# The rotary attention stage of a two-layer hybrid kernel: one wide product for four query copies, and a new order of work on all engines

**Profiler page.** One profiled execution on the slowest core, in us unless ns is written; L12 is line 12 of the kernel. 1 busy time (PEld: TensorE's weight loads), 2 busy tenths in 40 slices (PEclk: granted clock), 3 DMA queues, 4 the chain that ended last, 5 costly groups with the idle time before them and its releaser, 6 DMA issues. The chain is left out here.

```text
span 4352.8 us, 156200 instructions
## 1 busy us (share of the span) xinstructions
PE 3647.0 (84%) x55151; PEld 2629.1 (60%) x55151; DVE 3195.5 (73%) x11829; ACT 2312.2 (53%) x6822; POOL 1662.3 (38%) x2412
## 2 busy tenths in 40 slices
PE   5759999999999956889898899988888876777776
PEld 4636666666666644666666666666666654444544
DVE  5855555555555574999999999999999995555556
ACT  1336666666666634666666666666666641233331
POOL 1216666666666731122222222222222223333333
PEclk9979999999999997999999999999999986889986
DMA  4000000000000003212222212222212211000001
GB/s 102 0 0 1 1 0 0 0 0 0 0 0 0 1 28 59 41 36 44 46 43 42 46 34 45 45 43 42 46 36 42 45 39 51 2 0 0 0 0 39
DMA packets 347775, 108.94 MB, mean 25 GB/s; under 512 B 291256, under 2 KB 335824, under 8 KB 347216
## 3 DMA queue, kind: packets, MB, share of 16 engines
q1 hardware_dynamic: 339232, 97.35, 10.9%
q10 hardware_dynamic: 7984, 4.00, 0.4%
HBM read 54.09 MB, written 47.19 MB: 23 GB/s over the span
## 5 line engine op out<-in xcount | busy, mean ns | idle before, releaser
L628 POOL TENSOR_SCALAR soft_probs<-soft_probs,soft_inv 128x128 f32<-128x128 f32 (+1 forms) x1024 | 763.3, 763 | 408.5 <-DVE soft_inv L670 408.5
L1286 ACT COPY delta_featT<-delta_ps_f 128x512 f32<-128x512 f32 x1024 | 580.5, 617 | 401.0 <-PE delta_ps_f L1401 400.4
L726 ACT ACTIVATE soft_probs<-soft_probs,soft_neg_max 128x128 f32<-128x128 f32 (+1 forms) x1024 | 452.3, 444 | 358.6 <-DVE soft_neg_max L686 358.6
L664 DVE COPY soft_probsT<-soft_ps_t 128x768 f32<-128x768 f32 x256 | 245.1, 958 | 496.3 <-PE soft_ps_t L804 496.3
L1401 PE MATMUL delta_ps_f<-const_ident,delta_feat_k 128*128 128x128 f32 x2048 | 426.1, 290 | 113.7 <-issue 64.2
L1125 DVE SCALAR_TENSOR_TENSOR delta_feat_q<-delta_y_q 128x256 f32<-128x256 f32 x1024 | 493.0, 481 | 26.9 <-ACT delta_y_k L1312 24.2
L1132 DVE TENSOR_TENSOR delta_feat_k<-delta_y_k 128x256 f32<-128x256 f32 x1024 | 426.5, 417 | 0.0
L1401 PE MATMUL delta_ps_f<-const_ident,delta_feat_q 128*128 128x128 f32 x2048 | 396.4, 275 | 4.8 <-issue 4.8
L1386 PE MATMUL delta_ps_j<-w_delta_qkvb,delta_hT 128*128 128x512 f32 x768 | 388.4, 614 | 0.5 <-ACT delta_hT L1303 0.5
L1224 DVE TENSOR_TENSOR delta_products<-delta_solved,delta_coeff 128x31 f32<-128x31 f32 (+15 forms) x992 | 379.6, 383 | 5.4
L1222 DVE TENSOR_TENSOR delta_solved<-delta_solved,delta_products 128x31 f32<-128x31 f32 (+15 forms) x992 | 363.4, 366 | 21.6 <-issue 13.1
(11 more groups left out here) (261 smaller groups left out, 8189.3 us busy)
## 6 DMA issues: line engine op xcount, KB each, us to landing
delta_lanes<-scratch_gram SPq DMA_DIRECT2D x64, 272.0 KB, 3.8
scratch_solved<-delta_solved SPq DMA_DIRECT2D x64, 256.0 KB, 3.2
delta_inverse<-scratch_solved SPq DMA_DIRECT2D x256, 64.0 KB, 2.3
scratch_gram<-delta_gram SPq DMA_DIRECT2D x128, 68.0 KB
scratch_gram<-delta_gram SPq DMA_DIRECT2D x256, 34.0 KB, 2.1
scratch_before<-residual SPq DMA_DIRECT2D x32, 128.0 KB, 1.8
residual<-scratch_before SPq DMA_DIRECT2D x8, 512.0 KB, 10.6
scratch_after<-residual SPq DMA_DIRECT2D x256, 16.0 KB, 1.5
```

The source lines that it names most:

```text
L628: pool.tensor_scalar(probs[w][:, i, cols], probs[w][:, i, cols], inv[w][:, i, j:j + 1], None, ALU.mult).then_inc(probs_ready, 1)
L726: mm = act.activation(probs[w][:, i, cols], probs[w][:, i, cols], ACT.Exp, scale=-1.0, bias=neg_max[w][:, i, j:j + 1], accum_out=sums[w][: ...
L1286: act.copy(featT[i][:, :, :].rearrange("p n (c s) -> p c n s", c=2)[:, :, :, 0:L], ps_f[i][:, :].rearrange("p (c n s) -> p c n s", c=2, s= ...
```

**Timings so far.**

| | before |
|---|---|
| median of three runs | 4355.89 us (4354.19 to 4356.24) |
| the profiled execution | 4354.6 us, span 4352.8 us |
| TensorE products (PE) busy | 3647.0 us, 84% |
| VectorE (DVE) busy | 3195.5 us, 73% |
| ScalarE (ACT) busy | 2312.2 us, 53% |
| GpSimd (POOL) busy | 1662.3 us, 38% |
| granted TensorE clock from 3800 to 3840 us | 0.91 |
| PE busy in those 40 us | 30.04 us |
| DVE busy in those 40 us | 23.65 us |

**Computes.**

```python
def _L1_attn_b_ref(x, Wq, Wk, Wv, Wo, Wg1, Wg2, ln_w, ln_b):
    q, k = jax.nn.silu(x @ Wq), jax.nn.silu(x @ Wk)
    v = x @ Wv
    q, k, v = (split(q), split(k), split(v))      # 16 heads of 8 channels
    q, k = _rope(q), _rope(k)
    energy = jnp.einsum('bhnd,bhmd->bhnm', q, k)
    energy = energy * jnp.tril(jnp.ones((n, n)))
    out = jnp.einsum('bhnm,bhmd->bhnd', energy, v)
    out = out.transpose(0, 2, 1, 3).reshape(b, n, EMBED)
    out = out * jax.nn.sigmoid(x @ Wg1 @ Wg2)
    mu = out.mean(axis=-1, keepdims=True)
    var = ((out - mu) ** 2).mean(axis=-1, keepdims=True)
    out = (out - mu) / jnp.sqrt(var + EPS) * ln_w + ln_b
    return out @ Wo
...
x = x + _L1_attn_b_ref(_layernorm(x, axis=-1), ...)
```

**Modification.** The four query copies are now the moving side of a single 512-column product for each head group, in place of four of 128 columns. The state's part of the values (`from_state`) becomes a group of 16 products ahead of block 1's values instead of being mixed in with them. The lists of TensorE, VectorE, ScalarE and GpSimd are reordered: on TensorE the state product and the first projection come ahead of the first scores, the transposes of item `s` come in the middle of the step, and the last values group follows the query and key transposes; ScalarE makes `q_own` before it copies out the second block's values; VectorE takes the statistics, the state and the first SiLU ahead of the first mask.

```diff
@@ -1546,12 +1546,12 @@
             def step(s, u, live):
+                if live(0):
+                    ln_rstd(pool, mv, spread[:, :], rstd[:, :], const["neg_half"][:, 0:TB], ln_done, rstd_done, s)
                 if live(1):
...
                     ln_rstd(pool, mv2, spread2[:, :], rstd2[:, :], const["neg_half"][:, 0:TB], ln2_done, rstd2_done, s - 3)
-                if live(0):
-                    ln_rstd(pool, mv, spread[:, :], rstd[:, :], const["neg_half"][:, 0:TB], ln_done, rstd_done, s)
                 if live(1):
...
@@ -1594,23 +1594,27 @@
             def step(s, u, live):
+                if live(0):
+                    ln_stats(dve, tiles(residual, s), stats, mv, ln_done, s)
+                if live(2):
+                    state(s - 2)
+                if live(1):
+                    queries_and_keys(s - 1, 0)
                 if live(2):
                     mask(s - 2, 0, 0)
-                    state(s - 2)
-                    mask(s - 2, 0, 1)
                 if live(3):
...
                 if live(2):
-                    mask(s - 2, 0, 2)
-                if live(1):
-                    queries_and_keys(s - 1, 0)
-                if live(2):
-                    mask(s - 2, 0, 3)
+                    for g in range(1, G):
+                        mask(s - 2, 0, g)
                 if live(3):
...
                 if live(0):
-                    ln_stats(dve, tiles(residual, s), stats, mv, ln_done, s)
+                    dve.wait_ge(rstd_done, count(s, 2))
+                    if begun(s - 1):
+                        dve.wait_ge(xt_turned, count(s - 1))
+                    ln_apply(dve, xn, tiles(residual, s), mv, rstd, xn_ready)
                 if live(1):
...
@@ -1624,11 +1628,6 @@
                     mask(s - 2, 1, 3)
-                if live(0):
-                    dve.wait_ge(rstd_done, count(s, 2))
-                    if begun(s - 1):
-                        dve.wait_ge(xt_turned, count(s - 1))
-                    ln_apply(dve, xn, tiles(residual, s), mv, rstd, xn_ready)
                 if live(3):
...
@@ -1677,21 +1676,21 @@
                     projected(s - 1, 1 - u, 1)
+                if live(0):
+                    act.wait_ge(xt_turned, count(s))
+                    if begun(s - 1):
+                        act.wait_ge(p_done, count(s - 1, TB))
+                    act.copy(xT[:, :], ps_m[:, 0:S]).then_inc(xt_ready, 1)
                 if live(3):
...
                                    scale=weight["rot_ln_w"][:, 0:1]).then_inc(yt_ready, 1)
+                if live(1):
+                    split_heads(s - 1, 1 - u)
                 if live(2):
                     outputs(s - 2, 1)
-                if live(1):
-                    split_heads(s - 1, 1 - u)
-                if live(0):
-                    act.wait_ge(xt_turned, count(s))
-                    if begun(s - 1):
-                        act.wait_ge(p_done, count(s - 1, TB))
-                    act.copy(xT[:, :], ps_m[:, 0:S]).then_inc(xt_ready, 1)
             pipelined(act, B, LAG, step)
...
@@ -1705,26 +1704,31 @@
                 at = slice(j * P, (j + 1) * P)
+                for g in range(G):
+                    rows = slice(PAD * g, PAD * (g + 1))
+                    mm = pe.matmul(ps_s[g][:, :], qkT[w][rows, 1, at], q_own[w][rows, :, at], start=True, stop=True,
+                                   tile_position=(PAD * g, 0))
+                mm.then_inc(s_done, 1)
+            def part(r, g):
+                return ps_o[PAD * r:PAD * (r + 1), g * P:(g + 1) * P]
+            def from_state(item, w):
+                pe.wait_ge(ot_ready, count(item, TB, 1))
+                pe.wait_ge(kv_ready, count(item))
+                for g in range(G):
+                    for r in range(PER):
+                        pe.matmul(part(r, g), kv[:, PER * g + r, :], qkT[w][:, 0, P:S], start=(g == 0), stop=False)
+            def values(item, w, j, g):
+                pe.wait_ge(sm_ready, count(item, UNITS, G * j + g + 1))
+                if g == 0 and j == 0 and begun(item - 1):
+                    pe.wait_ge(ot_ready, TB * item)
                 for r in range(PER):
-                    for g in range(G):
-                        rows = slice(PAD * g, PAD * (g + 1))
-                        mm = pe.matmul(ps_s[g][:, r * P:(r + 1) * P], qkT[w][rows, 1, at], q_own[w][rows, r, at], start=True, stop=True,
-                                       tile_position=(PAD * g, 0))
-                mm.then_inc(s_done, 1)
-            def values(item, w, j, g):
-                pe.wait_ge(sm_ready, count(item, UNITS, G * j + g + 1))
-                if g == 0 and (j == 1 or begun(item - 1)):
-                    pe.wait_ge(ot_ready, TB * item + j)
-                part = lambda r: ps_o[PAD * r:PAD * (r + 1), g * P:(g + 1) * P]
-                for r in range(PER):
-                    mm = pe.matmul(part(r), v_pad[w][:, j, PER * g + r, :], sm[g][:, r, :], start=True, stop=(j == 0))
-                if j == 1:
-                    if g == 0:
-                        pe.wait_ge(kv_ready, count(item))
-                    for r in range(PER):
-                        mm = pe.matmul(part(r), kv[:, PER * g + r, :], qkT[w][:, 0, P:S], start=False, stop=True)
+                    mm = pe.matmul(part(r, g), v_pad[w][:, j, PER * g + r, :], sm[g][:, r, :], start=(j == 0), stop=(j == 0 or g == G - 1))
                 mm.then_inc(pv_done, 1)
...
@@ -1741,50 +1745,60 @@
                 if live(2):
-                    scores(s - 2, u, 0)
-                    if live(1):
+                    if begun(s - 4):
+                        pe.wait_ge(added, count(s - 4))
+                    elif live(1):
                         pe.wait_ge(xt_ready, count(s - 1))
-                    elif begun(s - 4):
-                        pe.wait_ge(added, count(s - 4))
                     pe.matmul(ps_m[:, :], qk[u][:, 0, 1, :], v_pad[u][:, 0, :, :].rearrange("p h c -> p (h c)"),
                               start=True, stop=True).then_inc(kv_done, 1)
+                if live(1):
+                    project(s - 1, 0)
+                if live(2):
+                    scores(s - 2, u, 0)
                 if live(3):
...
                     turn_back(s - 3, 1)
-                if live(1):
-                    project(s - 1, 0)
                 if live(2):
...
                     project(s - 1, 1)
+                if live(0):
+                    pe.wait_ge(xn_ready, count(s, 2))
+                    if live(2):
+                        pe.wait_ge(kv_ready, count(s - 2))
+                    elif live(1):
+                        pe.wait_ge(xt_ready, count(s - 1))
+                    pe.transpose(ps_m[:, 0:P], xn[:, 0, :], const["ident"][:, :])
+                    pe.transpose(ps_m[:, P:S], xn[:, 1, :], const["ident"][:, :]).then_inc(xt_turned, 1)
                 if live(2):
                     scores(s - 2, u, 1)
+                    if begun(s - 3):
+                        pe.wait_ge(y_ready, count(s - 3, TB))
+                    turn_back(s - 2, 0)
                 if live(3):
                     pe.wait_ge(yn_ready, count(s - 3, TB))
-                    if live(2):
+                    if live(0):
+                        pe.wait_ge(xt_ready, count(s))
+                    elif live(2):
                         pe.wait_ge(kv_ready, count(s - 2))
...
                 if live(2):
-                    if begun(s - 3):
-                        pe.wait_ge(y_ready, count(s - 3, TB))
-                    turn_back(s - 2, 0)
-                    for g in range(G // 2):
-                        values(s - 2, u, 1, g)
+                    from_state(s - 2, u)
+                    values(s - 2, u, 1, 0)
                 if live(3):
...
                 if live(2):
-                    for g in range(G // 2, G):
-                        values(s - 2, u, 1, g)
+                    values(s - 2, u, 1, 1)
+                    values(s - 2, u, 1, 2)
                 if live(1):
...
@@ -1794,16 +1808,8 @@
                     mm.then_inc(qk_turned, 1)
-                if live(0):
-                    pe.wait_ge(xn_ready, count(s, 2))
-                    if begun(s - 3):
-                        pe.wait_ge(added, count(s - 3))
-                    elif begun(s - 2):
-                        pe.wait_ge(kv_ready, count(s - 2))
-                    elif begun(s - 1):
-                        pe.wait_ge(xt_ready, count(s - 1))
-                    pe.transpose(ps_m[:, 0:P], xn[:, 0, :], const["ident"][:, :])
-                    pe.transpose(ps_m[:, P:S], xn[:, 1, :], const["ident"][:, :]).then_inc(xt_turned, 1)
+                if live(2):
+                    values(s - 2, u, 1, 3)
             pipelined(pe, B, LAG, step)
```

**Forecast.** No engine was taken as full; a ring of hand-overs through TensorE, ScalarE and VectorE bounds the rotary item. Saving 2.1 + 1.0 + 0.5, giving back 0.3 to 1.5, about 3.0 us times 31 = 93 us: 4263 us, range 4230 to 4300.

**Effect.** The kernel now needs 2.5% less time.

| | before | after |
|---|---|---|
| median | 4355.84 us (4354.19 to 4356.24) | 4244.71 us (4243.78 to 4247.08) |
| ratio | | 0.9748, 95% interval 0.9736 to 0.9760 |
| span of the profiled execution | 4352.8 us | 4242.0 us |
| PE busy | 3647.0 us, 84% | 3621.5 us, 85% |
| DVE busy | 3195.5 us, 73% | 3206.1 us, 76% |

The changed kernel is faster by 111.1 us. What the engines do in all has hardly changed; TensorE's busy time fell by 25.5 us and that of the others moved by 11 us at most. So the time has to be looked for in waits.

A forecast was written before the change was run, and what follows sets the result against it.

The forecast's parts named there:

- The wait of 2.12 us for the copies goes: Rotary stage, TensorE: state product, first projection and last values group go under ScalarE's copy work, saving 2.1 us an item.
- About 1.0 us from the state product at full clock and half a microsecond from what follows: TensorE after the wait for query copies: clock kept up saves about 1.0 us plus an estimated 0.5 us an item.
- The wide product brings little: Score products on TensorE: 32 narrow instructions took 1.17 us, one 512-column product at full clock takes 1.12 us.
- The masks take back 0.3 to 1.5 us an item, as TensorE now stands about 1 us more there, and the clock may fall again: First four masks: products that filled their time are gone, about 1 us more waiting; 0.3 to 1.5 us given back.
- Its 0.64 us for a mask: Time the prediction took for each mask, with TensorE standing through most of about 2.5 us at the first four.
- the risk: In part of the turns the clock may fall again before the second projection and scores, costing up to 1 us each.
- The sum: Rotary item: 2.1 + 1.0 + 0.5 us saved, 0.3 to 1.5 given back, about 3.0 us less; 93 us in all.

**Why the prediction was right, and which of its terms was off.**

The main cause of the measured outcome: in the kernel before, TensorE stood about 2.12 us in each of 32 items until ScalarE had made the four query copies, and in nearly every item its clock then ran at 1.2 GHz for a stretch. The change puts two true products, the state product and the first projection, into that time. With these two put back behind the scores, and VectorE's list of the first block with them, the changed kernel took 4352.87 us against 4352.86 us of the kernel before: all of the gain hangs on that. It has two parts of about equal size. With products without a use in the same wait, the kernel before took 4302.45 us, and the changed kernel with its start put back 4298.14 us; so keeping the clock at 2.4 GHz is worth 50 to 55 us. The other 53 us (4298.14 against 4244.71; 57 us by the ratios) come with the new order itself, on TensorE and VectorE together: true work stands where else there was idle time or useless work.

The forecast was 4263 us, in a range of 4230 to 4300 us; measured were 4244.71 us. Point by point:

- "The wait of 2.12 us for the copies goes": so it did. The scores carry no wait in the trace of after, but for 0.8 us ahead of the last item's, and all of TensorE's waits in a turn shrank from 4.07 to 1.54 us. The copies come no sooner, though: the scores still start 2.99 us after the query and key transposes, as before, and TensorE now works through that time.
- "About 1.0 us from the state product at full clock and half a microsecond from what follows": the sum of 1.5 us was right, and shown by itself. The useless products alone, which changed little but the clock, gave 50.4 / 31 = 1.63 us an item by the medians and 1.47 us by the distance of the items in the traces. The split holds only for the turn that was looked at, where the state product fell from 2.08 to 1.13 us; late in the stage it was the scores that paid 0.9 us. The Trainium skill's page "TensorE: Matmul & The Clock Gate", in "HAM oscillation — how this bites in real kernels", tells of a loop that waits on every tile and so starts every tile at the low clock again; the trace agrees in nearly every turn, with a granted clock of 0.90 over 23 turns before and 1.00 over 21 turns after, though two early turns with the same wait kept the full clock. Its section "What's actually happening" gives the clock a half and a full rate, and the stretches looked at here within one rate show 0.50 and 1.00.
- "The wide product brings little": right. Alone in the kernel before it made 4350.63 us against 4352.86 us, ratio 0.9996 (0.9987 to 1.0006); taken out of the changed kernel it left 4248.37 us.
- "The masks take back 0.3 to 1.5 us an item, as TensorE now stands about 1 us more there, and the clock may fall again": this term was mis-sized. The 3.0 us forecast take it as 0.6 us; 3.6 us counted as saved and 3.37 us measured leave 0.23 us, less than the 0.3 us at which its range began. The waits did not grow: at full clock the two before at the masks were 0.37 and 0.82 us, and the one for the normalised rows 0.90 us, 2.09 in all (1.77 in the next turn). After, the four at the masks are 1.03 us together and the one for the rows 0.35 us, 1.38 in all (1.60 in the next turn). The prediction counted the products that left that place, but not that TensorE had waited there already. Its 0.64 us for a mask is half of a row that joins two; the masks that stand alone take 0.68 or 0.69 us, which changes little. The waits in the kernel before:

```profile
3784.29 0.42 PE L1722 MATMUL rot_ps_o<-rot_sm,rot_v_pad 128*32 128x128 f32 x8 [0.37 <-DVE rot_sm L1585]
3785.53 0.43 PE L1722 MATMUL rot_ps_o<-rot_sm,rot_v_pad 128*32 128x128 f32 x8 [0.82 <-DVE rot_sm L1585]
3789.01 0.33 PE L1773 MATMUL rot_ps_m<-const_ident,rot_yn 128*128 128x128 f32 x1 [0.90 <-DVE rot_yn L91]
```

- The clock did not fall again either: it is 1.00 over 287 us. But the risk was real, at about the price of up to 1 us that the prediction had put on it. With only the state's part of the values mixed in again, the clock fell in two turns behind the pauses at the masks, for the second projection and scores, and each of these turns took about 0.95 us more than its like (14.91 and 14.90 us against 13.95 us).
- What was given back is of another kind: at full clock TensorE is busy 12.14 us a turn where it was busy 11.51 us. Of these 0.63 us, 0.37 lie in the values (4.07 us against 3.70); after, values which ran 24 instructions in a row come in eights, each with its own modelled end (0.43 us each, against 0.69 us for 16 of them). The rest was not traced to single groups.
- The sum: 3.0 us an item was forecast, 3.37 us was measured between the first and the last item transposes, or 104 us in place of 93. That is 11 of the 18 us by which the forecast was too high. The other 7 us lie outside these 31 distances. 4.5 us of them come before the stage's first transposes, and a kernel with the lists of before and useless products in the wait shows 3.7 us of it as well, though nothing ahead of that place differs; so most of it is variation between executions, and no merit or fault of the forecast.

What stays open: the start of the step was put back on TensorE and VectorE together, since VectorE's list follows the order in which TensorE ends its products. How much each list would lose alone was not measured. Nor was the early transpose of the next item undone. It is no gain of its own, for it stayed in the kernel that took 4352.87 us. That the new start needs it is read from the traces and not shown by a run: with it, the projection's input is ready about 6 us ahead of the projection (3840.77 against 3846.72); before, it was copied only at 3844.87, 0.4 us ahead of the scores that start at 3845.25.

**What to carry to other kernels.**

When an engine waits for the same hand-over on each turn, look for work of the neighbouring items that needs nothing of that hand-over, and move its inputs early enough that it can stand in the wait; here two products of about 1 us each, with VectorE's list set to match, were worth 108 us over 32 items (4352.87 against 4244.71 us). On TensorE such a wait had two prices here, its length and the clock of what ran after it, and a few useless products in the wait are a cheap way to measure the second alone. Before counting what a move takes away from another place, subtract the wait that is already there.

**What the runs showed of the hardware.**

The low clock does not stay with one product. In the kernel before, the wait ahead of the scores is about 2.12 us throughout, yet what stands behind it at the low clock shifts over the stage. Its PE timeline, two turns far apart:

```profile
3779.77 1.17 PE L1711 MATMUL rot_ps_s<-rot_q_own,rot_qkT 32*128 32x128 f32 x32 [2.12 <-ACT rot_q_own L1650]
3780.88 1.12 PE L1750 MATMUL rot_ps_m<-rot_v_pad,rot_qk 128*128 128x512 f32 x2
...
4102.61 2.09 PE L1711 MATMUL rot_ps_s<-rot_q_own,rot_qkT 32*128 32x128 f32 x32 [2.12 <-ACT rot_q_own L1650]
4104.63 1.68 PE L1750 MATMUL rot_ps_m<-rot_v_pad,rot_qk 128*128 128x512 f32 x2
```

At 3779.77 neither fell, and the turn took 15.71 us; the next took 15.36 us. In the turn that starts at 3845.25 us the scores took 1.17 us, as at full clock, and the state product 2.08 us; at 4102.61 the scores take 2.09 us, and that turn took 16.82 us. So one look at one turn misjudges which product pays, and a wait of this size does not bring the clock down each time. The waits of 0.72, 0.81 and 0.90 us in the same kernel with useless products put into the wait never brought it down: the granted clock is 1.00 from 3740 to 4200 us. Short pauses did not always leave it up, though: in the kernel with the state's part of the values mixed in, pauses of 0.67, 0.29, 0.17 and 0.17 us, one ahead of each group of block 0's values, stood ahead of both falls of the clock, and the same four pauses left it at full rate in other turns.
